# A later place for ScalarE's copy of the finished output bank in the non-causal attention

## The chip, the cores and the metric

One core of one Trainium2 chip runs the whole program. The metric is the device time of one execution in microseconds, less is better. An execution was also recorded by the hardware profiler; the times of single instructions come from that record.

## The reference

Two transformer layers over an input of 8 batches, 512 tokens, 128 channels, each followed by a residual and a layer norm. Layer 0 has causal attention and a mixture of experts, layer 1 has attention without a mask and a dense gated feed-forward of three more matrices. The change touches only the attention of layer 1:

```
def _L1_attn_ref(x, Wq, Wk, Wv):              # x: 8 x 512 x 128, H = 16 heads, D = 8
    q = heads(x @ Wq.T); k = heads(x @ Wk.T); v = heads(x @ Wv.T)
    q = q * cos + _rotate_half_interleaved(q) * sin
    k = k * cos + _rotate_half_interleaved(k) * sin
    attn = jnp.einsum('bhnd,bhmd->bhnm', q, k) * scale
    attn = jax.nn.softmax(attn, axis=-1)
    out = jnp.einsum('bhnm,bhmd->bhnd', attn, v)
    return out.transpose(0, 2, 1, 3).reshape(B, N, C)
```

## The kernel before

The program is written by hand for each engine, with semaphores between them: prologue, causal attention, mixture of experts, attention without a mask, dense feed-forward. Both attentions come from one function, `attention`, and a table, `Shapes`, that says what is done at which step; the stages are separate blocks, and the names of tiles in both attentions begin with a_.

**Groups and steps.** A batch of 512 tokens has 16 heads, worked through in four groups of four heads, so an attention has 32 groups, numbered n = 0 to 31; batch n // 4, and the first, second, third and fourth group of a batch. Without a mask a group has 16 steps u = 0 to 15: four tiles of 128 keys, each with four heads. At step u TensorE computes the scores of 128 keys by 512 queries for one head (`scores`, L505, into one of three banks a_ps_s), and the scores with keys and queries exchanged for the group after next (`maxima`, L520, into one of three banks a_ps_m). ScalarE turns the scores into probabilities (`exponentials`, L433, a_prob), and VectorE reduces the maxima bank to one column (L589, a_mx).

**Values products.** At odd steps TensorE also multiplies the probabilities with the values (`values`, L542), half a tile of four heads at a time, and adds up into a single bank, a_ps_o. The products of group n begin at its own step 7 (first half of tile 0) and go on at 9, 11, 13 and 15 and at steps 1, 3 and 5 of the group behind it. The bank's start at step 7 overwrites the group before, and so waits on the semaphore a_oT.

**The copy.** When all products of a group are in, ScalarE copies the bank to the tile a_oT (`out_read`, L441). It stands in ScalarE's order behind the exponential of step `sh.out_at` of the next group, and for the last group behind the loop. Its one copy lets TensorE start the bank anew (step 7) and, at step 11, transpose the tile (job "norm", L483), from which VectorE divides by the sum (L607, L609).

**Other jobs in the steps.** Behind step 1 TensorE transposes the maxima (job "maxT", L479); ScalarE copies them behind the exponential of step 2 (a_mrow, L417), and SyncE sends them into a row of the stacked queries (L317). The scores of the next group's step 0 wait for that DMA. For the coming batches there are jobs at fixed steps: the transposed input at step 7 of a batch's third group, keys at its step 15, queries at step 7 of the fourth, values at step 15 of the first. GpSimd then rotates keys and queries.

**SyncE's queue.** For each group it sends the row of maxima of the next one. In the first group of a batch, behind the row of maxima for the second, it issues the 24 transfers that stack the next batch's keys and queries (`stack`, L305 and L310), and behind these the row of maxima for the third group. The buffers of keys and queries are two, taken in turn.

The order on ScalarE that the change concerns:

```
for n in range(G):
    for u in range(U):
        exponentials(n, u)
        if u == sh.out_at and n:
            out_read(n - 1)
        for name, m in sh.behind(n, u, 1):
            if name not in ("norm", "proj"):
                read_out(name, m)
out_read(G - 1)
```

and on TensorE, in `values`:

```
if j == 0 and half == 0:
    after(pe, s_oT, n)
```

Of the kernel before, what the change touches and what calls it, by code (L numbers as in the profile page):

```python
# [135 lines left out]
class Shapes:  # L136


    def __init__(self, causal):
        if causal:  # L140

            self.score = [[(0, 0, T)], [(1, 0, T - P), (3, T - P, P)], [(2, 0, T - 2 * P)]]
            self.maxima = [[(3, 0, T)], [(2, 0, T - P), (0, T - P, P)], [(1, 0, T - 2 * P)]]

            self.values = {9: [(0, 0, 0)], 11: [(0, 0, 1)], 1: [(1, 1, 0), (1, 1, 1)], 3: [(1, 3, 0), (1, 3, 1)],
                           5: [(1, 2, 0), (1, 2, 1)]}
            self.order = [0, 1, 3, 2]
            self.out_at = 6
            self.small = {3: "maxT", 9: "norm"}
            self.large = {(0, 11): ("yT", -1), (1, 5): ("proj", -1), (1, 11): ("v", 1), (2, 5): ("xT", 2),  # L150
                          (2, 11): ("k", 2), (3, 7): ("q", 2)}
        else:
            self.score = [[(j, 0, T)] for j in range(QT)]
            self.maxima = [[(i, 0, T)] for i in range(QT)]
            self.values = {7: [(0, 0, 0)], 9: [(0, 0, 1)], 11: [(0, 1, 0)], 13: [(0, 1, 1)], 15: [(0, 2, 0)],
                           1: [(1, 2, 1)], 3: [(1, 3, 0)], 5: [(1, 3, 1)]}
            self.order = [0, 1, 2, 3]
            self.out_at = 5
            self.small = {1: "maxT", 11: "norm"}
            self.large = {(0, 15): ("v", 1), (2, 7): ("xT", 2), (2, 15): ("k", 2), (3, 7): ("q", 2)}  # L160
        self.tiles = len(self.score)
        self.units = self.tiles * HG
        self.tile_of = {j: k for k, pieces in enumerate(self.score) for j, _, _ in pieces}
        self.piece_of = {j: (col, w) for pieces in self.score for j, col, w in pieces}
# [1863 lines left out]
```

How the kernel before makes its waits and increments, by code:

```python
def layernorm_phase(dve, out, src, stats, mv, rs, tmp, sem, n, phase, past=None):  # L35
    var, y, half, t = (tmp[:, i, :] for i in range(4))
    I32 = mybir.dt.int32
    if phase > 0:
        dve.wait_ge(sem, n * LN_STEPS + LN_DONE[phase - 1])
    if phase < 2 and past is not None:
        by_itself(dve, past)
    if phase == 0:
# [50 lines left out]
    def wait(done):  # L97
        dve.wait_ge(sem, base + done)
# [31 lines left out]
def after(eng, sem, count):  # L130
    if count > 0:
        eng.wait_ge(sem, count)
# [161 lines left out]
                def stack(b):  # L295
                    r = b % 2
                    if b >= 2:
                        sp.wait_ge(s_score, (b - 1) * NG * U)
                    for name, dst, s_dst, hi_rows, lo_rows in (("k", kst[r], s_kst[r], (D, 2 * D), (0,)),
                                                               ("q", qst[r], s_qst[r], (0, D), (2 * D,))):
                        sp.wait_ge(s_hi[name], b + 1)
                        for i in range(HG):
                            for row in hi_rows:
                                sp.dma_start(dst[QUAD * i + row:QUAD * i + row + D, :, :].bitcast(F32),
                                             hi[name][QUAD * i:QUAD * i + QUAD, :].bitcast(F32)).then_inc(s_dst, 16)
                        sp.wait_ge(s_lo[name], b + 1)
                        for i in range(HG):
                            for row in lo_rows:
                                sp.dma_start(dst[QUAD * i + row:QUAD * i + row + D, :, :].bitcast(F32),
```

## Time and profile before

| what | value |
|---|---|
| median of 3 runs | 1528.22 us (1521.24 to 1531.16) |
| the profiled execution | 1531.16 us, of which its span from the first to the last instruction 1529.4 us |
| mean granted TensorE clock over the span | 0.807 |
| busy over the span: TensorE | 1275.1 us |
| busy over the span: VectorE | 919.0 us |
| busy over the span: ScalarE | 785.3 us |
| busy over the span: GpSimd | 520.4 us |
| the attention without a mask | about 766 to 1246 us |

The profile names engines PE (TensorE), PEld (its weight loads, which overlap PE), DVE (VectorE), ACT (ScalarE), POOL (GpSimd) and SPq (SyncE's queue of transfers); L441 is line 441 of the kernel. A tile is written as out<-in, with its shape, and xN counts instructions that the view has put together. In brackets, or behind the bar, stands how long the engine was idle just before, and whose work ended that. The granted clock is TensorE's, as a share of 2.4 GHz; it is either 1.0 or 0.5 (1.2 GHz), and other figures are means over a stretch. Times are in us unless a row says ns.

### The profile page before, as it was taken

Reading aid. Unit: us, or ns where it says so; the run is one execution under the profiler, and the core shown is the slowest. Engines: PE = TensorE matmul, PEld = TensorE weight load, DVE = VectorE, ACT = ScalarE, POOL = GpSimd, SP = SyncE. Lnnn points to the kernel's source line nnn. Section 1 sums busy time; section 2 is a strip of 40 time slices with the busy share of each in tenths; the row PEclk is TensorE's granted clock in tenths of the full one; section 3 lists DMA queues with packets and bytes.
Section 4 is the critical chain, followed back from the end, with each engine's and each line's share of the span. In section 5 each row is a group of like instructions: output and inputs, shape, how many; then the busy total and the mean of one; then the engine's idle time right before and its main releaser. Section 6 shows DMA issues by size and latency. Waiting matters only on the chain. (4 is left out here: it accounts for less than half of the span.)

```text
span 1529.4 us, 24659 instructions
## 1 busy us (share of the span) xinstructions
PE 1275.1 (83%) x8443; PEld 724.5 (47%) x8443; DVE 919.0 (60%) x2838; ACT 785.3 (51%) x1543; POOL 520.4 (34%) x476
## 2 busy tenths in 40 slices
PE   3588888899895877893499889889889978999997
PEld 1345444444453645661244334334333346888885
DVE  3556765666673593537489678788686432434542
ACT  1145554455463843523077567566566534655553
POOL 3324541553321664644303203203120004544543
PEclk9997966657685898995589689889685669999998
DMA  4212202201301203431332032121130000000000
GB/s 101 31 35 43 40 15 33 43 18 28 43 2 55 87 0 90 106 58 31 52 96 39 6 44 29 15 43 27 17 43 2 1 15 8 14 14 14 14 21 14
DMA packets 55932, 53.00 MB, mean 35 GB/s; under 512 B 8000, under 2 KB 38720, under 8 KB 55824
## 3 DMA queue, kind: packets, MB, share of 16 engines
q1 hardware_dynamic: 51808, 48.33, 16.0%
q0 software_dynamic: 3696, 2.76, 1.3%
q8 instruction: 61, 1.00, 0.3%
q14 instruction: 47, 0.39, 0.1%
q10 hardware_dynamic: 320, 0.52, 0.1%
HBM read 15.74 MB, written 8.06 MB: 16 GB/s over the span
## 5 line engine op out<-in xcount | busy, mean ns | idle before, releaser
L433 ACT ACTIVATE a_prob<-a_ps_s 128x512 f32<-128x512 f32 (+1 forms) x896 | 463.3, 565 | 371.9 <-PE a_ps_s L505 369.7
L589 DVE TENSOR_REDUCE a_mx<-a_ps_m 128x1 f32<-128x512 f32 x512 | 327.2, 682 | 114.2 <-PE a_ps_m L520 112.9
L520 PE MATMUL a_ps_m<-a_kst,a_qst 24*128 24x512 f32 (+3 forms) x1024 | 342.9, 547 | 46.7 <-DMA a_qst<-a_lo_q 37.0
L505 PE MATMUL a_ps_s<-a_qst,a_kst 25*128 25x512 f32 (+3 forms) x1024 | 296.3, 542 | 64.3 <-DMA a_qst<-a_mrow 57.3
L542 PE MATMUL a_ps_o<-a_prob,a_vst 128*32 128x256 f32 (+2 forms) x3840 | 342.2, 453 | 3.6 <-issue 1.7
L586 DVE CUSTOM_DVE_ANT_0 a_junk<-a_ps_m,maskw 128x384 f32<-128x384 f32 (+3 forms) x512 | 225.6, 486 | 148.6 <-PE a_ps_m L520 147.8
L505 PEld LDWEIGHTS a_ps_s<-a_qst,a_kst 25*128 25x128 f32 x1024 | 137.0, 229 | 247.6 <-ACT a_prob L433 90.6
L520 PEld LDWEIGHTS a_ps_m<-a_kst,a_qst 24*128 24x128 f32 x1024 | 158.9, 231 | 83.7 <-issue 40.5
L371 POOL TENSOR_SCALAR_AFFINE_SELECT a_prob<-a_prob 128x512 f32<-128x512 f32 x128 | 79.8, 637 | 261.4 <-ACT a_prob L433 261.4
L542 PEld LDWEIGHTS a_ps_o<-a_prob,a_vst 128*32 128x32 f32 x3840 | 96.1, 125 | 129.9 <-issue 90.7
L338 POOL TENSOR_TENSOR a_rot_k<-a_rot_k,sin_table 128x512 f32<-128x512 f32 x16 | 20.4, 1274 | 301.0 <-DVE a_rot_k L597 301.0
L1687 POOL TENSOR_TENSOR f_hid_lo<-f_gelu_h,f_hid_hi 128x512 fp32r<-128x512 f32 x64 | 83.1, 1299 | 101.4 <-ACT f_hid_hi L1650 101.4
L1725 PE MATMUL f_ps_h<-f_hid_hi,f_h_hi 128*128 128x512 f32 x256 | 103.3, 404 | 4.4 <-POOL f_hid_lo L1687 4.4
L1727 PE MATMUL f_ps_h<-f_hid_lo,f_h_hi 128*128 128x512 f32 x256 | 101.4, 396 | 0.0
L1687 POOL TENSOR_TENSOR f_hid_lo<-f_gated_h,f_hid_hi 128x512 fp32r<-128x512 f32 x32 | 41.5, 1297 | 174.9 <-ACT f_hid_hi L1639 174.1
L1726 PE MATMUL f_ps_h<-f_hid_hi,f_h_lo 128*128 128x512 f32 x256 | 100.5, 393 | 0.0
L483 PE MATMUL a_ps_x<-ident,a_oT 128*128 128x128 f32 x256 | 55.2, 353 | 2.9 <-ACT a_oT L441 1.6
L1725 PEld LDWEIGHTS f_ps_h<-f_hid_hi,f_h_hi 128*128 128x128 f32 x256 | 48.6, 190 | 16.0 <-POOL f_hid_lo L1687 6.7
L1822 DVE SCALAR_TENSOR_TENSOR f_u<-f_th,f_ps_a 128x512 f32<-128x512 f32 x32 | 21.8, 683 | 56.3 <-ACT f_th L1634 56.3
L483 PEld LDWEIGHTS a_ps_x<-ident,a_oT 128*128 128x128 f32 x256 | 35.4, 175 | 41.2 <-issue 29.2
L1727 PEld LDWEIGHTS f_ps_h<-f_hid_lo,f_h_hi 128*128 128x128 f32 x256 | 48.6, 190 | 11.1
L1726 PEld LDWEIGHTS f_ps_h<-f_hid_hi,f_h_lo 128*128 128x128 f32 x256 | 48.7, 190 | 10.1
(290 smaller groups left out, 1892.5 us busy)
## 6 DMA issues: line engine op xcount, KB each, us to landing
a_kst<-a_hi_k SPq DMA_DIRECT2D x128, 64.0 KB
a_qst<-a_hi_q SPq DMA_DIRECT2D x128, 64.0 KB
f_w<-in_L_ffn_W_dram SPq DMA_DIRECT2D x21, 256.0 KB, 3.6
a_kst<-a_lo_k SPq DMA_DIRECT2D x64, 64.0 KB
a_qst<-a_lo_q SPq DMA_DIRECT2D x64, 64.0 KB
x_tiles<-in_L_attn_x_dram SPq DMA_DIRECT2D x8, 256.0 KB, 4.8
normed_rows_dram<-f_nrm SPq DMA_DIRECT2D x8, 256.0 KB, 2.3
f_hT_hi<-expert_sums_dram SPq DMA_DIRECT2D x4, 512.0 KB, 5.9
```

The lines of the kernel that those rows point to most:

```text
L371: pool.affine_select(out=diag, in_=diag, compare_op=ALU.is_ge, fill=0.0, base=0, pattern=[[0, HG], [1, P]], channel_multiplier=-1).then_in ...
L433: act.activation(prob[k][:, i, 0:w], ps_s[g % SB][:, 0:w], ACT.Exp, scale=float(D) ** -0.5)\
L483: last = pe.transpose(ps_x[:, P * i:P * i + P], oT[:, P * i:P * i + P], ident[:, :])
L505: last = pe.matmul(ps_s[g % SB][:, col:col + w], kst[r][lo_row:end, t, P * j:P * j + P], qst[r][lo_row:end, t, T - w:T], start=True, stop= ...
L520: last = pe.matmul(ps_m[g % MB][:, col:col + w], qst[r][lo_row:end, t, P * j:P * j + P], kst[r][lo_row:end, t, 0:w], start=True, stop=True)
L542: last = pe.matmul(ps_o[VW * i:VW * i + VW, end - w:end], vst[b % 2][:, j, HG * t + i, :], prob[k][:, i, col + at:col + at + w], start=(j ...
L586: ins = dve.tensor_tensor_reduce(junk[g % MB][:, col:col + w], bank[:, col:col + w], maskw[:, T - w:T], 1.0, -3.0e38, ALU.add, ALU.max, out)
L589: ins = dve.reduce_max(out, bank[:, col:col + w], AX.X)
L1687: pool.tensor_tensor(dst, src[:, :], hi.bitcast(F32), ALU.subtract).then_inc(s_lo, 1)
L1725: pe.matmul(out, w_hi[w][:, k, cols], hi, start=start, stop=False)
L1726: pe.matmul(out, w_lo[w][:, k, cols], hi, start=False, stop=False)
L1727: return pe.matmul(out, w_hi[w][:, k, cols], lo, start=False, stop=stop)
```

## The change

The step behind which ScalarE's copy of the finished bank stands goes from 5 to 7 in the shape without a mask. The causal shape keeps its 6. No instruction is added or dropped.

```
@@ class Shapes, __init__, the shape without a mask @@
             self.order = [0, 1, 2, 3]
-            self.out_at = 5
+            self.out_at = 7
             self.small = {1: "maxT", 11: "norm"}
```

ScalarE's instructions at the start of the second attention, groups 1 and 2, as the program issues them (- before, + after; a_mrow is the copy of the maxima):

```order
-L433 ACTIVATE a_prob<-a_ps_s 128x512 x3
-L441 ACTIVATE a_oT<-a_ps_o 128x512
-L433 ACTIVATE a_prob<-a_ps_s 128x512 x13
-L417 ACTIVATE a_mrow<-a_ps_x 16x128
-L433 ACTIVATE a_prob<-a_ps_s 128x512 x3
-L441 ACTIVATE a_oT<-a_ps_o 128x512
+L433 ACTIVATE a_prob<-a_ps_s 128x512 x5
+L441 ACTIVATE a_oT<-a_ps_o 128x512
+L433 ACTIVATE a_prob<-a_ps_s 128x512 x11
+L417 ACTIVATE a_mrow<-a_ps_x 16x128
+L433 ACTIVATE a_prob<-a_ps_s 128x512 x5
+L441 ACTIVATE a_oT<-a_ps_o 128x512
```

Between the copy of the maxima and that of the bank there are now five exponentials, those of steps 3 to 7, where there were three, and eleven follow it where thirteen did; the same holds for each of the groups 1 to 31.

TensorE's order is the same in both kernels. Its steps 6, 7 and the start of 8 in an ordinary group (in brackets the semaphores on which an instruction waits):

```order
L505 MATMUL a_ps_s<-a_qst,a_kst 128x512 [waits a_exp]
L520 MATMUL a_ps_m<-a_kst,a_qst 128x512 [waits a_mx]
L505 MATMUL a_ps_s<-a_qst,a_kst 128x512 [waits a_exp]
L520 MATMUL a_ps_m<-a_kst,a_qst 128x512 [waits a_mx]
L542 MATMUL a_ps_o<-a_prob,a_vst 32x256 [waits a_oT,a_exp]
L542 MATMUL a_ps_o<-a_prob,a_vst 32x256 x3
L505 MATMUL a_ps_s<-a_qst,a_kst 128x512 [waits a_exp]
L520 MATMUL a_ps_m<-a_kst,a_qst 128x512 [waits a_mx]
```

Nothing moved here: the values product that waits for the copy (a_oT) still stands behind scores and maxima of step 7 and ahead of those of step 8.

## Rows read from the trace of the kernel before

**Rows 1.** Windows view of the second attention: busy time of each engine, then PEclk, DMA share, GB/s.

```profile
766.00:1182.00 416.00, 372.11 (x2954) 151.10 (x2953) 324.02 (x691) 269.70 (x537) 75.94 (x60) 0.81 0.20 32
1182.00:1246.00 64.00, 53.86 (x351) 18.71 (x348) 26.34 (x87) 32.80 (x62) 0.00 (x0) 0.61 0.00 1
```

**Rows 2.** Groups of instructions by line, 765 to 1246 us: busy us, mean ns | idle before.

```profile
L589 DVE TENSOR_REDUCE a_mx<-a_ps_m 128x1 f32<-128x512 f32 x482 | 309.2, 682 | 95.7 <-PE a_ps_m L520 94.4
...
L542 PE MATMUL a_ps_o<-a_prob,a_vst 128*32 128x256 f32 x2048 | 199.9, 470 | 3.4 <-issue 1.7 <-ACT a_oT L441 0.6
...
L505 PE MATMUL a_ps_s<-a_qst,a_kst 25*128 25x512 f32 x512 | 167.0, 595 | 32.9 <-DMA a_qst<-a_mrow 32.9
```

**Rows 3.** Tile view of a_oT, second attention, ScalarE: idle before the copy (us, times).

```profile
  PE a_ps_o L542: 2.7, 2
```

**Rows 4.** Timeline, group 8, steps 6 to 8, full clock: start us, us, engine, line.

```profile
881.50 0.49 PE L505 MATMUL a_ps_s<-a_qst,a_kst 25*128 25x512 f32 x1
881.81 0.57 ACT L441 ACTIVATE a_oT<-a_ps_o 128x512 f32<-128x512 f32 x1
882.29 1.05 ACT L433 ACTIVATE a_prob<-a_ps_s 128x512 f32<-128x512 f32 x2
882.48 0.64 PE L542 MATMUL a_ps_o<-a_prob,a_vst 128*32 128x256 f32 x8 [0.28 <-issue]
883.05 0.50 PE L505 MATMUL a_ps_s<-a_qst,a_kst 25*128 25x512 f32 x1
883.58 0.60 ACT L433 ACTIVATE a_prob<-a_ps_s 128x512 f32<-128x512 f32 x1 [0.25 <-PE a_ps_s L505]
```

**Rows 5.** Timeline, group 11 (fourth of its batch), steps 6 to 8, full clock.

```profile
927.32 0.49 PE L505 MATMUL a_ps_s<-a_qst,a_kst 25*128 25x512 f32 x1
927.63 0.57 ACT L441 ACTIVATE a_oT<-a_ps_o 128x512 f32<-128x512 f32 x1
928.57 0.64 PE L542 MATMUL a_ps_o<-a_prob,a_vst 128*32 128x256 f32 x8
930.76 0.69 DVE L589 TENSOR_REDUCE a_mx<-a_ps_m 128x1 f32<-128x512 f32 x1 [0.88 <-PE a_ps_m L520]
```

**Rows 6.** Timeline, group 10 (third of its batch), steps 6 and 7, half clock.

```profile
912.25 0.79 PE L505 MATMUL a_ps_s<-a_qst,a_kst 25*128 25x512 f32 x1
913.08 1.09 ACT L433 ACTIVATE a_prob<-a_ps_s 128x512 f32<-128x512 f32 x2
913.11 1.29 DVE L589 TENSOR_REDUCE a_mx<-a_ps_m 128x1 f32<-128x512 f32 x2 [0.45 <-PE a_ps_m L520]
913.13 1.08 PE L542 MATMUL a_ps_o<-a_prob,a_vst 128*32 128x256 f32 x8
```

**Rows 7.** Timeline, SyncE's queue in batch 2, and scores behind two of the six stalls.

```profile
881.13 5.72 SPq L305 DMA_DIRECT2D a_kst<-a_hi_k  x8
...
898.45 0.55 SPq L317 DMA_DIRECT2D a_qst<-a_mrow  x1
...
906.52 0.79 PE L505 MATMUL a_ps_s<-a_qst,a_kst 25*128 25x512 f32 x1 [5.37 <-DMA a_qst<-a_mrow]
...
1020.38 0.79 PE L505 MATMUL a_ps_s<-a_qst,a_kst 25*128 25x512 f32 x1 [3.33 <-DMA a_qst<-a_mrow]
```

**Rows 8.** Timeline, TensorE in group 29, 1189 to 1193 us.

```profile
1189.60 0.49 PE L520 MATMUL a_ps_m<-a_kst,a_qst 24*128 24x512 f32 x1 [0.70 <-DVE a_mx L589]
...
1191.06 0.30 PE L479 MATMUL a_ps_x<-ident,a_mx 128*128 128x128 f32 x1 [0.40 <-DVE a_mx L589]
...
1192.83 0.79 PE L520 MATMUL a_ps_m<-a_kst,a_qst 24*128 24x512 f32 x1
```

**Rows 9.** Timeline, ScalarE's copies in groups 12, 26 and 27.

```profile
940.10 0.57 ACT L441 ACTIVATE a_oT<-a_ps_o 128x512 f32<-128x512 f32 x1
...
1148.71 0.60 ACT L441 ACTIVATE a_oT<-a_ps_o 128x512 f32<-128x512 f32 x1
...
1164.23 0.60 ACT L441 ACTIVATE a_oT<-a_ps_o 128x512 f32<-128x512 f32 x1
```

More of the change, by code:

```diff
@@ L157, in __init__ @@
             self.order = [0, 1, 2, 3]
-            self.out_at = 5
+            self.out_at = 7
             self.small = {1: "maxT", 11: "norm"}
```

## The prediction

> **What bounds the kernel now.** I read the page first, then one window that holds the second attention, then its ScalarE copies one by one. The page shows TensorE as by far the busiest engine. The edit touches only the non-causal shape, so only the second attention counts, from about 766 us to 1246 us. The windows view puts TensorE at 372.11 of 416 us in its main part, with VectorE at 324.02 and ScalarE at 269.70, and a granted clock of 0.81 [rows 1]. So TensorE leads, and what matters is what TensorE waits for. The grouped view of the same stretch names one large wait: 32.9 us of its idle time ended when the DMA of the row of maxima landed, while VectorE's reduction alone spent 94.4 us waiting for TensorE [rows 2]. ScalarE is the one with room, and a wait of ScalarE is cheap unless TensorE stands behind it.
>
> **What the change takes away.** ScalarE's copy of the finished output bank (a_oT from a_ps_o) stood behind the exponential of step 5. The copies together waited for TensorE only 2.7 us, in two cases [rows 3]; the change can win back no more than that, and one of the two is the copy after the loop, which doesn't move. In the ordinary group the last values product is done before ScalarE comes to the copy. So the removed wait is worth 0 us.
>
> **What it adds.** The copy also frees the bank. The first values product of the group (step 7, first half of tile 0) waits for it, and TensorE executes in order: behind that wait stand the step's own job, then scores and maxima of step 8 and all that follows; VectorE waits for those maxima and ScalarE for those scores. With the change the two exponentials of steps 6 and 7 run ahead of the copy. The trace has no such order, so I rebuild it from rows, in three kinds of group.
>
> Full clock, group 8 [rows 4]. The scores of steps 6 and 7 start at 881.50. An exponential starts about 0.53 us after its scores do (883.05 to 883.58). Two in a row take 1.05 us and one 0.57, so the second begins 0.48 to 0.49 after the first. The copy ended at 882.38 and the values product started at 882.48, so TensorE already waited for the copy here (0.28 us idle) and sees it after 0.10. New: exponential 6 at 882.04, exponential 7 at 882.53, copy 883.02 to 883.59, values product at 883.69 instead of 882.48: **1.21 us later**.
>
> Full clock, the fourth group of a batch, group 11 [rows 5]. Scores start at 927.32; by the same steps exponential 6 at 927.86, copy at 928.84 to 929.41, product at 929.51 instead of 928.57: **0.94 us later**.
>
> Half clock, group 10 [rows 6]. Scores take 0.79 us, exponential 6 starts at 913.08, the copy would run from 914.06 to 914.66 and the product start at 914.76 instead of 913.13: **1.63 us later**.
>
> **Which of these stay on the path.** Thirty-one copies lie in the loop (groups 1 to 31). In batches 1 to 6 the SyncE queue starts the stacking of the next batch's keys and queries in the first group (881.13), issues its 24 transfers, and only then the row of maxima for the third group (898.45), whose scores begin at 906.52, after 5.37 us of idle TensorE [rows 7]. The queue starts behind step 2 of the batch's first group, ahead of the edit. So what TensorE loses at step 7 of the first two groups of a batch, at most 2 x 1.63 = 3.26 us, goes into that stall; the shortest of the six is 3.33 us [rows 7]. Twelve groups (4, 5, 8, 9, ... 24, 25) cost nothing. If that cover were gone they would cost 12 x 1.2 = 14.4 us.
>
> Nineteen are left. Groups 1 and 2 at 1.21, group 3 at 0.94; the fourth groups 7, 11, 15, 19, 23 at 0.94; the third groups 6, 10, 14, 18, 22, which follow the stall at half clock, at 1.63; groups 26 to 31, nearly all at half clock (0.61 granted on average after 1182 [rows 1]), at 1.63. Sum: 2.42 + 0.94 + 4.70 + 8.15 + 9.78 = **26.0 us**.
>
> Can other engines give part of it back? At half clock no: VectorE runs dry in each pair of steps, 0.45 us before 913.11 for one [rows 6]. At full clock VectorE is nearly the bound: it may hold three banks of maxima, 3 x 0.68 us of work [rows 2]. But in group 11 it is already dry just behind this place, 0.88 us before 930.76 [rows 5], so a late product makes it later. Bounds of the new waits: 17.9 us if all at full clock is swallowed (11 x 1.63), 40.4 if the stalls cover nothing (26.0 + 14.4); above that only the clock. I take 26.0, nearest to the rows.
>
> **The clock.** Two copies at full clock are 12.47 us apart (927.63 to 940.10 [rows 5, 9]), two at half clock 15.52 (1148.71 to 1164.23 [rows 9]): a group at half clock costs 3.05 us more. Each stall brings the clock down (scores take 0.79 us behind it, 0.49 before [rows 4, 7]), and so can small gaps: 0.70 and 0.40 us within 1.5 us, both waits for VectorE, and the matmuls from 1192.83 on take 0.79 us where they took 0.49 [rows 8]. The new idle time at step 7, 0.9 to 1.5 us, is of that size, so I expect the clock to fall at many of them. Against it stand the stalls: the groups behind them were at half clock anyway, and the last six groups were nearly all at half clock and can only gain. I count four of the eight full-clock groups on the path for one group each, 4 x 3.05 = 12.2, and about 10 back from shorter half-clock stretches late in the stage: **net +2 us**.
>
> The Trainium skill, page "TensorE: Matmul & The Clock Gate", section "Why this matters for your kernels", says that it is long idle gaps between bursts of matmuls that send the clock to half rate. By that rule the new waits alone would leave the clock as it is and the sum would stay at 26.0. The trace disagrees at 1189 to 1193 us [rows 8], and the measurement decides.
>
> **Sum.** 26.0 + 2 = 28 us. The profiled execution took 1531.2 us and would take 1559; it was the slowest of three and lies 2.9 us above their median of 1528.2. So I predict **1556 us**, 1.8% slower.
>
> **Rivals.**
> First, the clock collapses: every new wait pulls it down and the second attention runs at half clock throughout. The eight full-clock groups on the path cost 8 x 3.05 = 24.4 more, and their waits 1.63 each, 5.0 more; the covered pairs take 2 x (15.52 + 1.63) = 34.3 us against 2 x 12.47 + 5.48 (a sixth of 32.9) = 30.4, six times 3.9 = 23. Together 26 + 24 + 5 + 23 = 78 us: 1606. For it speaks [rows 8]; against it that the clock came back in the batch shown, 0.79 us at 912.25 and 0.49 at 927.32 [rows 5, 6]. Half of it, +39, would be 1567.
> Second, VectorE's backlog swallows the full-clock waits, and the half-clock ones shrink since exponentials 6 and 7 and the next weight loads are ready earlier: some 10 us, 1538. Against it is VectorE's dry spell [rows 5].
> Third, not slower: the stalls, shortened from 5.5 by 2.5 us, no longer pull the clock down. A batch then loses no half-clock stretch behind its stall (some 20 us, 1.3 groups, 4 us); six batches give 24 us, and three of the last six groups at full clock 3 x 3.05 = 9 more: 26 - 24 - 9 = -7, so 1521. It decides from the point where the rest of the stall is too short to be noticed. Against it: behind the shortest stall, of 3.33 us, matmuls take 0.79 us, the half-clock figure [rows 7], and the waits before it add gaps of their own.
> Fourth, the change doesn't do what it says. The order of the instructions shows the copy two exponentials later in every group, so this has next to no chance.
>
> **How the numbers follow.** Forecast (waits on the path, clock shares about as before, +15 to +38 us) 0.74; clock collapse in whole or half, over +38: 0.12; swallowed, 0 to +15: 0.10; clock kept, not slower: 0.04, half of it faster by over 1% (all six of the last groups at full clock). About 1% (15 us) is what a measurement of this kernel can tell from no change. So slower 0.86, same 0.12, faster 0.02. The range 1540 to 1586 leaves out the lower half of the swallowed case, the clock kept, and the upper part of the collapse.
>
> **What would show it.** Right: the values products show a wait for ACT a_oT, some 25 to 31 times, 1 to 1.6 us each, where it was 0.6 us in all [rows 2]; the six stalls for the row of maxima are 2 to 3 us shorter each, 32.9 falling to about 18; groups 26 to 31 lie 17 us apart at half clock instead of 15.5. Step by step wrong: if stalls keep their length, the first two groups did not lose time; if copies at half clock stay 15.5 apart, the wait is taken up elsewhere; if the mean granted clock of the stage leaves 0.75 to 0.83, my clock term is wrong, below for the first rival, above for the third.

## The result, and the profile after

The changed kernel took 1599.7 us at the median of four runs (1583.9 to 1609.5), the kernel before 1529.7: 4.3% slower, ratio 1.043 (1.034 to 1.053). The forecast was 1556, with a range to 1586. The direction was right, but the forecast loss was less than half of what came; the time lies outside the range, near the first rival (1606). The profiled execution took 1577.7 us, less than any of the four; the spans of the executions go roughly with the mean granted clock (1576.0 us at 0.773, 1582.2 at 0.772, 1593.2 at 0.768, 1602.8 at 0.751, 1607.8 at 0.753). A ratio, here and below, is formed from the executions near the fastest of their kernel, while a median is over all of them, so that the two can differ by some microseconds.

I compare the part of the second attention from the first copy of the bank to the last, and call it the loop. The tile view of a_oT gives its ends, for the changed kernel:

```profile
L441 ACT ACTIVATE a_oT<-a_ps_o x32: 597/605/606, 791.7 to 1284.5; 128x512 f32<-128x512 f32 x32
...
  PE a_ps_o L542: 2.0, 1
...
  PE a_ps_o L542: 35.3, 24
```

The same row of the kernel before:

```profile
L441 ACT ACTIVATE a_oT<-a_ps_o x32: 570/597/598, 784.6 to 1237.6; 128x512 f32<-128x512 f32 x32
```

So the loop took 492.8 us instead of 453.0, 39.8 more; the other 7 us of the profiled difference (46.6 of the spans) lie ahead of the loop, where the instructions are the same: in the kernels below, whose code up to there is the same too, the first copy starts anywhere from 773 to 808 us. So a difference of 10 or 20 us between two whole executions can come from a part that no edit touches, and the loops of the profiles are the closer comparison. The second row of the first fence is ScalarE's own wait, now 2.0 us in one case, where it was 2.7 in two [rows 3]. The third has grown: 24 of the step-7 products waited 35.3 us for the copy, where two had waited 0.6.

The grouped view of the changed kernel's second attention answers [rows 2]:

```profile
L589 DVE TENSOR_REDUCE a_mx<-a_ps_m 128x1 f32<-128x512 f32 x492 | 315.1, 683 | 132.9 <-PE a_ps_m L520 132.0
...
L542 PE MATMUL a_ps_o<-a_prob,a_vst 128*32 128x256 f32 x2048 | 216.9, 506 | 45.9 <-ACT a_oT L441 35.3 <-ACT a_prob L433 10.6
...
L505 PE MATMUL a_ps_s<-a_qst,a_kst 25*128 25x512 f32 x512 | 175.9, 628 | 2.2 <-DMA a_qst<-a_mrow 1.5 <-DMA a_qst<-a_lo_q 0.6
```

Two things are to be seen. The idle time ahead of the values products rose from 3.4 to 45.9 us, and the idle time ahead of the scores, nearly all of it the stalls for the row of maxima, went from 32.9 to 2.2 (1.5 of it for the row of maxima): together only 11.8 us more. And one scores matmul takes 628 ns in the mean where it took 595, one values product 506 where it took 470. The windows view of the two loops, first the kernel before, shows where the rest of the time went:

```profile
784.60:1237.60 453.00, 407.24 (x3181) 161.20 (x3178) 331.18 (x727) 290.34 (x575) 75.94 (x60) 0.79 0.16 23
```

```profile
791.70:1284.50 492.80, 436.63 (x3177) 168.32 (x3177) 331.52 (x725) 291.41 (x574) 75.96 (x60) 0.72 0.15 21
```

With the same instructions TensorE was busy 29.4 us longer, and the granted clock went from 0.79 to 0.72; VectorE and ScalarE worked as long as before. What happens around one wait is seen in the timeline of group 5, at the step that [rows 4] shows for group 8:

```profile
853.02 0.49 PE L520 MATMUL a_ps_m<-a_kst,a_qst 24*128 24x512 f32 x1
...
854.92 1.08 PE L542 MATMUL a_ps_o<-a_prob,a_vst 128*32 128x256 f32 x8 [1.41 <-ACT a_oT L441]
...
855.93 0.79 PE L505 MATMUL a_ps_s<-a_qst,a_kst 25*128 25x512 f32 x1
```

Ahead of the gap a matmul takes 0.49 us, behind it 0.79, and the values product 1.08 where it took 0.64 [rows 4]. From 830 to 853 us the granted clock had been 1.00. The next group's stall is 1.52 us long.

Not each wait goes with a fall of the clock. In groups 7 and 8 the values product behind the gap still took 0.64 us:

```profile
889.54 0.64 PE L542 MATMUL a_ps_o<-a_prob,a_vst 128*32 128x256 f32 x8 [0.93 <-ACT a_oT L441]
...
902.94 0.64 PE L542 MATMUL a_ps_o<-a_prob,a_vst 128*32 128x256 f32 x8 [1.50 <-ACT a_prob L433]
```

The other 10.6 us of idle time ahead of the products are seven gaps of 1.5 us at the same step, put down to the exponential of step 7, which is the instruction ahead of the copy.

### The profile page after: what moved, and what is told of

Its sections match the earlier page's. It is cut to its first block and busy times, and to the rows that moved or that the text cites. A ratio compares the mean times of both kernels' runs of the same rounds, so it can differ in the third digit from the quotient of the medians.

```text
span 1576.0 us, 24659 instructions
## 1 busy us (share of the span) xinstructions
PE 1314.0 (83%) x8443; PEld 735.4 (47%) x8443; DVE 922.8 (59%) x2838; ACT 788.1 (50%) x1543; POOL 519.3 (33%) x476
## 5 line engine op out<-in xcount | busy, mean ns | idle before, releaser
L542 PE MATMUL a_ps_o<-a_prob,a_vst 128*32 128x256 f32 (+2 forms) x3840 | 365.5, 480 | 45.9 <-ACT a_oT L441 35.3
L520 PE MATMUL a_ps_m<-a_kst,a_qst 24*128 24x512 f32 (+3 forms) x1024 | 348.1, 570 | 46.9 <-DMA a_qst<-a_lo_q 36.9
L505 PE MATMUL a_ps_s<-a_qst,a_kst 25*128 25x512 f32 (+3 forms) x1024 | 309.3, 567 | 31.4 <-DMA a_qst<-a_mrow 22.8
L505 PEld LDWEIGHTS a_ps_s<-a_qst,a_kst 25*128 25x128 f32 x1024 | 141.6, 238 | 226.9 <-issue 108.8
L542 PEld LDWEIGHTS a_ps_o<-a_prob,a_vst 128*32 128x32 f32 x3840 | 99.4, 130 | 181.6 <-issue 90.8
L483 PE MATMUL a_ps_x<-ident,a_oT 128*128 128x128 f32 x256 | 60.5, 380 | 3.6 <-ACT a_raw_q L406 1.9
L483 PEld LDWEIGHTS a_ps_x<-ident,a_oT 128*128 128x128 f32 x256 | 39.0, 189 | 46.6 <-issue 34.2
L1822 DVE SCALAR_TENSOR_TENSOR f_u<-f_th,f_ps_a 128x512 f32<-128x512 f32 x32 | 21.8, 683 | 56.4 <-ACT f_th L1634 56.4
```

The source lines that it names most:

```text
L483: last = pe.transpose(ps_x[:, P * i:P * i + P], oT[:, P * i:P * i + P], ident[:, :])
L505: last = pe.matmul(ps_s[g % SB][:, col:col + w], kst[r][lo_row:end, t, P * j:P * j + P], qst[r][lo_row:end, t, T - w:T], start=True, stop= ...
L520: last = pe.matmul(ps_m[g % MB][:, col:col + w], qst[r][lo_row:end, t, P * j:P * j + P], kst[r][lo_row:end, t, 0:w], start=True, stop=True)
L542: last = pe.matmul(ps_o[VW * i:VW * i + VW, end - w:end], vst[b % 2][:, j, HG * t + i, :], prob[k][:, i, col + at:col + at + w], start=(j ...
```

## The experiments

My theory after this comparison (A): the new waits cost their length, and each also leaves TensorE idle so that the clock falls, in the covered groups too. The first rival (B): the waits cost their length alone, and the lower clock of the changed kernel is chance. The second (D): the later copy costs through something else on ScalarE or in the transposes of step 11.

The kernel before was measured again beside each set of four: 1532.3 us with the first four kernels below, 1530.2 with the next four and 1531.3 with the last four. A ratio stands with its 95% interval.

**One step less.** `self.out_at = 6` in place of 7.

> The copy behind the exponential of step 6 (non-causal), one exponential ahead of it instead of two. Theory A (waits of TensorE at step 7, and each of them also pulls the clock down): a wait of about 0.4 to 0.7 us at full clock and 1.1 at half; +20 to +45 us on the kernel before, that is 1550 to 1575. Theory B (waits alone, the clock as before, the slow median of the changed kernel being chance): 0.49 us less per exposed group than with step 7, so +17 us, 1547. Theory C (only an idle time as long as with step 7 lets the clock fall): the clock of the kernel before, +17 or less.

1558.1 us, ratio 1.022 (1.012 to 1.033). Idle ahead of the values products 30.3 us, stalls 0, loop 473.0 us at clock 0.73. The shorter waits did not leave the clock where it was: theory A, and theory B's 1547 (ratio 1.010) lies below the interval.

**The copy late, and the products late too.**

```
-            self.values = {7: [(0, 0, 0)], 9: [(0, 0, 1)], 11: [(0, 1, 0)], 13: [(0, 1, 1)], 15: [(0, 2, 0)],
-                           1: [(1, 2, 1)], 3: [(1, 3, 0)], 5: [(1, 3, 1)]}
+            self.values = {9: [(0, 0, 0)], 11: [(0, 0, 1)], 13: [(0, 1, 0)], 15: [(0, 1, 1)], 1: [(1, 2, 0)],
+                           3: [(1, 2, 1)], 5: [(1, 3, 0)], 7: [(1, 3, 1)]}
```

> The copy at step 7 as in the change, and every values product two steps later (first at 9, last at 7 of the next group), so that copy and first product stand to each other as before the change. Theory A and B: no new wait, so the time of the kernel before within 5 us, and its stalls of about 33 us back. Theory D (the later place of the copy costs in itself, through the transposes of step 11 or ScalarE's order): 20 us or more above before.

1522.4 us, ratio 0.994 (0.989 to 0.999), a little more below before than the 5 us expected. Idle ahead of the values products 3.4 us again, stalls 33.7. The place of the copy costs nothing in itself; what costs is that the bank's first product stands two exponentials closer to it.

**Only in the first and second group, only in the third and fourth.** `if u == (7 if n % NG < 2 else 5) and n:` in the loop on ScalarE, and the same with `>= 2`.

> The copy at step 7 only in the first and second group of a batch, at 5 in the third and fourth. Theory B: 12 of these waits end in the stall for the row of maxima, 4 lie in the first and last batches on the path (groups 1, 28, 29; 1.2 to 1.6 us each), so +4 us. Theory A: the waits pull the clock down in groups that ran at full clock, +10 to +25 us, and the stalls shrink from 33 us to under 15.

> The copy at step 7 only in the third and fourth group of a batch. Theory B: 16 waits on the path, 10 at 1.63 and 6 at 0.94 us, +20 to +22 us, stalls as before (33 us). Theory A: the same waits and a lower clock in the fourth groups and behind, +25 to +40 us; stalls still 25 us or more.

The first took 1557.9 us, ratio 1.023 (1.012 to 1.035), the second 1577.1 at the median against 1532.3, for which there is no interval: its four executions lie apart, three at 1572 to 1584 and one at 1544.1. So the first and second groups, whose waits I had counted at nothing in twelve of fifteen, cost 26 us at the median; the three others (1, 28 and 29) were forecast at 1.21 + 2 x 1.63 = 4.5 us. The grouped view of this first kernel and the window over its loop:

```profile
L542 PE MATMUL a_ps_o<-a_prob,a_vst 128*32 128x256 f32 x2048 | 222.7, 519 | 24.6 <-ACT a_oT L441 13.4 <-ACT a_prob L433 10.5
...
L505 PE MATMUL a_ps_s<-a_qst,a_kst 25*128 25x512 f32 x512 | 178.0, 640 | 0.0
```

```profile
772.90:1245.20 472.30, 437.53 (x3177) 165.47 (x3177) 332.36 (x725) 291.45 (x574) 75.89 (x60) 0.71 0.16 22
```

The loop has 21.2 us more idle time ahead of its products than before and 32.9 less in stalls, so TensorE stands idle less, and still the loop took 472.3 us, 19.3 more, at a clock of 0.71. That is theory A alone. In the second kernel the stalls stayed (32.8 us), and the waits grew by 21.8, as both theories had it. It lost 45 us at the median, but 12 in the shortest of its executions. In its profile the loop took 481.9 us at a clock of 0.77, 28.9 more than before, while 23.8 of the 52.7 us between the spans lie ahead of the loop, where nothing was changed. So what the exposed groups lose beyond their waits is some 7 us in this loop; the runs do not settle it.

**Work in the gap.** To part the wait from the clock, TensorE does a matmul in the gap whose result nobody reads:

```
+                def filler(g, w):
+                    after(pe, s_exp, g - SB + 1)
+                    pe.matmul(ps_s[g % SB][:, 0:w], weights["k"][:, :], xT[:, 0:w], start=True, stop=True)
...
+                        if not causal and u == 7:
+                            filler(n * U + u + 1, 384)
```

> The changed kernel, and ahead of each step-7 values product TensorE does one more matmul whose result nobody reads: 128x128 by 384 columns, all 128 rows, into the scores bank of step 8, which is overwritten. It fits into the wait (about 0.8 us in a gap of 0.93 to 1.51 at full clock, 1.6 in 1.75 at half). Theory A (the idle time lets the clock fall): the waits stay, the clock stays up, and the time comes down from 1600 to 1540 to 1565. If the lower clock has another cause: 1595 or more, by the added work.

> The kernel before with the same matmul at the same place, where there is no gap for it: the price of that work where it isn't hidden, some 0.5 us in 8 full-clock groups and 1.6 in 11 half-clock ones, +20 us, less what more rows at work win back of the clock: 1530 to 1550.

On the changed kernel it took 1555.8 us, ratio 1.014 (1.005 to 1.022): 44 us less than the 1599.7 without the added work, whose ratios (1.043 and, measured again below, 1.051) lie well above this interval. The grouped view (the added lines move line numbers: L547 is the values product, L510 the scores, L499 the added matmul, two records each) and the window over the loop:

```profile
L547 PE MATMUL a_ps_o<-a_prob,a_vst 128*32 128x256 f32 x2048 | 198.8, 468 | 11.2 <-ACT a_oT L441 6.5 <-ACT a_prob L433 4.0
...
L510 PE MATMUL a_ps_s<-a_qst,a_kst 25*128 25x512 f32 x512 | 166.5, 590 | 17.9 <-DMA a_qst<-a_mrow 17.9
L499 PE MATMUL a_ps_s<-a_xT,heads_k 128*128 128x384 f32 x64 | 38.0, 684 | 0.0
```

```profile
792.40:1262.50 470.10, 432.74 (x3237) 170.24 (x3237) 330.63 (x725) 290.39 (x573) 76.03 (x60) 0.81 0.15 22
```

The scores matmul is back at 590 ns and the clock at 0.81, the copies stand where the change put them, and 17.9 us of stalls are back. The loop is 17.1 us longer than before. On the kernel before, the same added work took 1538.7 us, ratio 1.012 (1.004 to 1.020), 8 us more at the median. Its loop, though, is 7.0 us shorter than before in the profile, at a clock of 0.87, and its first copy 13.7 us later, in a part that is the same:

```profile
798.30:1244.30 446.00, 414.12 (x3243) 168.46 (x3240) 330.75 (x727) 288.11 (x575) 76.03 (x60) 0.87 0.16 23
```

So the added matmuls lift the clock also where there is no new gap to fill (3.4 us of idle time ahead of the products went, and 22.1 us of the stalls are left), and what they cost is not resolved. The two kernels show that the clock follows TensorE's own work; whether the added matmuls lift it by filling idle time or simply by being there is not told apart. With the same added work in both kernels, the late copy costs 24.1 us in the profiled loops (470.1 against 446.0) and 17 at the medians.

**Work in the stalls.** Four such matmuls of 512 columns at step 0 of the third group of batches 1 to 6, ahead of the wait for the row of maxima:

```
+                    if not causal and u == 0 and t == 2 and 1 <= b <= 6:
+                        for _ in range(4):
+                            filler(g, T)
```

> The kernel before with four matmuls of 128x128 by 512 columns, results unread, at the start of the third group of batches 1 to 6, ahead of the wait for the row of maxima: 4.3 us of work at full clock in stalls of 3.3 to 6.4. Theory A: the clock stays up behind the stall, six half-clock stretches of 14 to 24 us go, each worth 3 to 4 us: 1505 to 1515. If a stall isn't what brings the clock down: 1530 to 1535.

> The copy at step 7 with all values products two steps later, and the four matmuls in the stalls. Theory A: as with them in the kernel before, 1500 to 1512, since the shift alone gave 1522.

On the kernel before: 1511.3 us, ratio 0.991 (0.987 to 0.995). With all values products two steps later as well: 1507.3 us, ratio 0.986 (0.980 to 0.992), the fastest median found, though the intervals of the two overlap; both beat the kernel before and the changed one. The loop of the first, and the stall of its group 10, which took 5.37 us before [rows 7] (L513 are the scores, L499 the four added matmuls, two records each):

```profile
780.10:1195.40 415.30, 389.71 (x3229) 165.34 (x3226) 328.91 (x727) 287.10 (x576) 75.82 (x60) 0.94 0.17 25
```

```profile
893.10 3.70 PE L499 MATMUL a_ps_s<-a_xT,heads_k 128*128 128x512 f32 x8
898.65 0.50 PE L513 MATMUL a_ps_s<-a_qst,a_kst 25*128 25x512 f32 x1 [1.85 <-DMA a_qst<-a_mrow]
```

TensorE still waits, but 1.85 us, and the scores behind it run at 0.50 us where they took 0.79. The profiled loop is 37.7 us shorter; at the medians the gain is half of that, 18.9 us, since the profiled execution, at 1488.7 us, was the fastest of twelve.

**The changed kernel again.**

> The changed kernel itself again, for a second profile and its size: how much of the loss is clock. Theory A: the waits of the step-7 products come to 42 to 46 us again, since their lengths follow from the order; stalls near 0; what differs from the first profile is the time at half clock in the loop, and with it the time, 1575 to 1610.

1596.4 us, ratio 1.051 (1.039 to 1.062). Its grouped view and the window over its loop (791.5 to 1300.1 us):

```profile
L542 PE MATMUL a_ps_o<-a_prob,a_vst 128*32 128x256 f32 x2048 | 229.1, 533 | 46.7 <-ACT a_oT L441 36.0 <-ACT a_prob L433 10.7
L505 PE MATMUL a_ps_s<-a_qst,a_kst 25*128 25x512 f32 x512 | 182.5, 663 | 0.0
```

```profile
791.50:1300.10 508.60, 453.14 (x3177) 167.21 (x3177) 333.20 (x725) 292.38 (x574) 76.01 (x60) 0.67 0.14 20
```

The same waits (46.7 us against 45.9), no stall, and the loop 55.6 us longer than before, not 39.8: between two executions of one program the waits add up to nearly the same, and the clock does not stay the same.

**The covered and the exposed groups with added work.** The two kernels that have the late copy only in the first and second, or only in the third and fourth groups, with the 384-column matmul in the groups that have the late copy.

> The copy at step 7 in the first and second group of a batch only, and in these groups the unread 384-column matmul ahead of the step-7 product. Theory A: with the clock held, the waits of the twelve groups end in the stalls as the prediction had it, so 1528 to 1542 where the same kernel without that matmul took 1558; stalls of 10 to 20 us are left. If the covered waits cost by themselves: 1550 or more.

> The copy at step 7 in the third and fourth group of a batch only, with the unread matmul in those groups. Theory A: the waits themselves (about 21 us) stay, the added work costs little, and the clock is as before or better: 1540 to 1558, where the same kernel without it took 1577.

Covered groups: 1535.9 us, ratio 1.009 (1.002 to 1.016), stalls 16.9 us. Exposed groups: 1551.1 us, ratio 1.023 (1.013 to 1.033), stalls 32.2 us. Over the medians of before that is 5 us where the same groups cost 26 without the added work, and 20 where they cost 45; the ratios put the two at about 14 and 35 us, with wide intervals. In the profiled loops it is 1.4 us (454.4, clock 0.80) where it was 19.3, and 8.4 (461.4, clock 0.83) where it was 28.9. All three measures agree on the direction for the covered groups; for the exposed ones it rests on the profiles, since the runs without the added work spread too far.

**A tail at half clock.** On top of the fastest version, `filler(n * U + u + 1, 256)` at the odd steps of groups 30 and 31.

> The faster version (all values products two steps later, four unread matmuls in each stall) with one more unread matmul of 256 columns at every odd step of groups 30 and 31, which have no maxima products and ran at half clock for 31 us. If the clock stays up there: 3 to 6 us less, 1500 to 1505. If it falls all the same, or the work costs what the clock gives: 1507 to 1515.

1511.8 us, ratio 0.990 (0.985 to 0.996): no gain, a miss on the hopeful side. From 1165 to 1195 us the granted clock was 0.50, though TensorE was busy all the time. The first added matmul starts at 1179.75; six of them take 1.22 us each, and the seventh and all behind it 0.70 (L503 is the added matmul, two records each):

```profile
1198.37 0.70 PE L503 MATMUL a_ps_s<-a_xT,heads_k 128*128 128x256 f32 x2
```

So the clock did come back, in the second half of the stretch with the added work. In the kernel without it the clock was 0.50 from 1165 to 1190, nearly to the end of its loop. The added work cost what the clock gave: the loop took 418.6 us against 413.1.

## Why the prediction was wrong, by its steps

**The removed wait is worth nothing: right.** ScalarE's wait was 2.7 us and is 2.0.

**Length of the new waits: right.** Forecast were delays of 0.94, 1.21 and 1.63 us. The changed kernel shows gaps of 0.93, 1.50 (0.28 of them there before) and 1.75, and 42.5 us more idle time ahead of the values products; the forecast's 26.0 for the nineteen and 14.4 for the twelve make 40.4.

**Waits on the path, 26.0 us: of the right order, not measured alone.** The changed kernel with work in the gaps takes 26 us more than before at the median (1555.8 against 1530.2), about 21 (8 to 34) by its ratio and 17.1 in the profiled loop; the exposed groups alone, with it, 20 at the median and 8.4 in the loop, for waits forecast at 20 to 22. The added work fills part of the waits and lifts the clock by itself, so none of these is the term. That the first of them equals the forecast is chance.

**Twelve groups cost nothing, since a stall covers them: wrong as it stood.** The cover is there: with work in the gaps 17.9 us of stalls are left, the forecast's "about 18", and with that work the kernel with only the first and second groups late costs 5 us at the median. But behind a wait that a stall covers the clock can fall all the same, and the slower groups use up the whole stall and more: without the added work the stalls went to 2.2 and 0.0 us, and the kernel with only the first and second groups late lost 26 us at the median, 19.3 in the loop, against 4.5 forecast for its three groups on the path. The step priced the covered wait as time and not as something that acts on the clock.

**Clock term, net +2 us: this is the step that failed.** I expected the clock to fall in four of eight groups on the path, for one group each, and took 10 us back elsewhere. Measured against the 26 us of waits, the rest of the difference of the loops is 13.8 us in one profile and 29.6 in the other, and 44 us of the 70 between the medians. The windows say it without the forecast's 26: with the same instructions TensorE's busy time in the loop rose by 29.4 and 45.9 us, its idle time by only 10.4 and 9.7. The clock of the loop, 0.72 and 0.67, left the 0.75 to 0.83 that the forecast had named as its bounds, on the side of the first rival. Two errors are in it. Only the eight groups on the path were counted: second groups such as 5, which ran at full clock and were covered, lost it too. And the 10 us taken back rested on one slow stretch of one profile; in the second profile of the changed kernel the products of groups 26 to 31 start 16.7 to 17.7 us apart, all behind gaps of 1.70 to 1.76 us at half clock. The row that should have weighed more was [rows 8]: 0.70 and 0.40 us of idle time were enough there. In the changed kernel's first profile the gaps of 0.93 us mostly left the clock up, and behind fifteen of the other twenty-five, of 1.41 to 1.76 us, the values product ran at half clock, in some cases already ahead of the gap.

**The rivals.** The first, collapse of the clock, had 0.12, and it is the one that came: 1600 and 1596 us at the medians of the two measurements, against its 1606. Its figure is nearer than its picture, a stage at half clock throughout: the clock did come back in most batches (0.72 and 0.67 on average, not 0.5), and the profiled loops are 40 and 56 us longer, not 78. Against the second, VectorE's backlog, stands the idle time itself: VectorE waited 132.0 us for maxima where it was 94.4. The third, not slower because shortened stalls keep the clock, had the right mechanism at the wrong place: stalls short enough do keep the clock (1.85 us behind four matmuls), but the change shortened them by idling elsewhere.

**The rule weighed.** That only long gaps between bursts matter ("TensorE: Matmul & The Clock Gate", "Why this matters for your kernels", in the Trainium skill) failed here in one direction: with one gap of 0.93 to 1.76 us in each group, most of them over 1.4 us, the clock of the loop fell from 0.79 to 0.72 and 0.67. In the other direction the trace agrees: behind stalls of 3.3 to 6.4 us the scores ran at half clock, and with work in them the loop's clock rose to 0.94.

## What to carry to other kernels

An idle gap of TensorE has two prices, its length and the clock behind it, and the second can be the larger; count the gap also where a later stall hides its length. In this kernel the second price was paid behind some gaps and not behind others. Before moving a copy, look at who waits for the buffer that it frees and how many steps later, not only at the wait of the engine that copies. And where TensorE must wait, a matmul whose result nobody reads can be worth more than it costs: the kernel here gained 0.9% that way and 1.4% with the products moved two steps as well.

## What the runs showed of the hardware

In a stretch of matmuls that use 24 or 25 rows, or 32 columns, TensorE ran at 2.4 GHz ahead of 1.41 us of idle time and at 1.2 behind it; behind two later gaps, of 0.93 and 1.50 us, it stayed at 2.4, and so it did behind 1.85 us that followed four full-size matmuls. Nor is idle time needed for the clock to stay low: from 1165 to 1195 us of the last kernel TensorE was busy throughout at 1.2 GHz. Work of 38.0 us, added in the gaps, made the program 44 us faster at the median. One program took 1577.7 us at a granted clock of 0.773 and 1604.5 at 0.751, 1.7% apart with the same instructions, and the part ahead of the loop, the same in all kernels, ended anywhere from 772.9 us (clock 0.78 from 40 us on) to 808.4 (0.68). So a change of one or two per cent needs more than one execution.
